# Unit 0's operands and weight blocks in the order of its products, and down rows kept in four places

**Trace summary.** How to read it: one execution, slowest core, us unless ns; L and a number is a source line. 1 busy time by engine, 2 the same in 40 slices (tenths; PEclk the granted TensorE clock), 3 DMA queues, 4 the chain that set the end, 5 groups by cost and what they waited for, 6 DMA issues and landing times.

```text
span 1525.4 us, 30598 instructions
## 1 busy us (share of the span) xinstructions
PE 1461.1 (96%) x12133; PEld 1205.1 (79%) x12164; DVE 1003.3 (66%) x1348; ACT 706.0 (46%) x1149; POOL 332.1 (22%) x390
## 2 busy tenths in 40 slices
PE   5797799999999999999999999999999999999997
PEld 3686687887878788887878788787878878787883
DVE  5587477676757667665766766575776757576566
ACT  5576464553534355353435434353544535354342
POOL 4476012121121212012121201212221122222000
PEclk9899899999999999999999999999999999999999
DMA  4274896656666565766555475665557566555623
GB/s 145 103 223 167 306 242 181 205 168 194 187 186 178 163 208 149 208 192 181 183 163 191 149 225 184 173 189 164 183 156 221 183 189 197 144 180 156 197 105 83
DMA packets 175972, 274.57 MB, mean 180 GB/s; under 512 B 125296, under 2 KB 125872, under 8 KB 158448
## 3 DMA queue, kind: packets, MB, share of 16 engines
q1 hardware_dynamic: 175856, 272.83, 59.3%
HBM read 215.78 MB, written 27.39 MB: 159 GB/s over the span
## 4 chain that ended last, share of the span: by engine, by line
issue 70%; POOL 15%; PE 10%; DMA 2%; DVE 1%; ACT 1%; SPq 1%; POOLq 0%; DVEq 0%; ACTq 0%
PE banks L1201 7%; POOL xs L534 3%; PE banks L1328 2%; POOL ssum L526 2%; POOL ssum L528 2%; POOL ssum L518 1%; POOL rstd L485 1%; POOL xs L524 1%; POOL ssum L519 1%; POOL tmpw L509 1%; DMA wwin<-ws_scratch 1%; POOL stage L492 1%; POOL xs L521 1%; POOL tmpw L499 1%; PE banks L1392 0%
## 5 line engine op out<-in xcount | busy, mean ns | idle before, releaser
L1201 PE MATMUL banks<-hT,wwin 128*128 128x256 f16 x7680 | 871.7, 274 | 36.0 <-ACT ta L630 20.2
L1201 PEld LDWEIGHTS banks<-hT,wwin 128*128 128x128 f16 x7680 | 752.7, 98 | 130.7 <-issue 21.0
L1201 PE MATMUL banks<-hT,wres 128*128 128x256 f16 x3072 | 361.9, 275 | 3.9 <-DVE wres L859 3.9
L1201 PEld LDWEIGHTS banks<-hT,wres 128*128 128x128 f16 x3072 | 302.7, 99 | 44.0 <-DVE hT L1021 4.3
L880 DVE TENSOR_TENSOR tcd<-banks,tcd 128x512 f32<-128x512 f32 x128 | 88.5, 691 | 224.1 <-PE banks L1201 224.1
L910 DVE TENSOR_TENSOR runmax<-tcd,runmax 128x1024 f32<-128x1024 f32 x112 | 141.1, 1260 | 112.6 <-ACT tcd L656 112.6
L1328 PE MATMUL banks<-tern,q 128*128 128x512 bf16 x930 | 210.5, 379 | 1.6
L630 ACT COPY ta<-banks 128x512 f32<-128x512 f32 x128 | 74.9, 585 | 218.1 <-PE banks L1201 218.1
L1328 PEld LDWEIGHTS banks<-tern,q 128*128 128x128 bf16 x960 | 93.9, 98 | 103.4
L919 DVE TENSOR_TENSOR h<-h,banks 128x1024 f32<-128x1024 f32 x128 | 154.8, 1211 | 0.0
L665 ACT ACTIVATE tcd<-tcd,unscale 128x512 f32<-128x512 f32 x128 | 92.4, 722 | 133.9 <-DVE tcd L880 132.3
(11 more groups left out here) (111 smaller groups left out, 859.5 us busy)
## 6 DMA issues: line engine op xcount, KB each, us to landing
wwin<-ws_scratch SPq DMA_DIRECT2D x120, 1280.0 KB, 5.7
xres<-in_x_dram SPq DMA_DIRECT2D x68, 256.0 KB, 7.1
out_dram<-xres SPq DMA_DIRECT2D x128, 128.0 KB, 2.4
xin<-in_x_dram SPq DMA_DIRECT2D x60, 256.0 KB, 4.1
ws_scratch<-wwin SPq DMA_DIRECT2D x8, 1280.0 KB, 7.4
stage<-in_L_cond_up_w_dram SPq DMA_DIRECT2D x16, 512.0 KB, 5.3
sc<-scale_scratch SPq DMA_DIRECT2D x60, 128.0 KB, 3.7
q<-in_L_cond_down_w_dram SPq DMA_DIRECT2D x5, 1024.0 KB, 8.2
```

Of the source, the lines that this page charges most:

```text
L1201: last = pe.matmul(ps[:, jj * TH:(jj + 1) * TH], wtile(u, w, w_part, jj, k), hT[:, par, a, a_part, k, :], start=fresh and first, stop=jj = ...
```

**Timings so far.**

| what | before |
|---|---|
| time, median of three runs (1527.66 to 1530.12) | 1527.86 us |
| the profiled execution's own time | 1527.22 us |
| its span in the profile | 1525.4 us |
| PE busy | 1461.1 us, 96% |
| PEld / DVE / ACT / POOL busy | 1205.1 / 1003.3 / 706.0 / 332.1 us |
| PE busy in 0 to 20, 20 to 40, 40 to 60, 60 to 80 us | 10.29, 11.74, 13.82, 17.12 us |
| PE busy in 80 to 100, 100 to 120, 120 to 140 us | 19.94, 16.99, 18.39 us |
| PE busy in 140 to 160, 160 to 180, 180 to 200 us | 15.58, 9.56, 18.98 us |
| DVE busy in 80 to 100, 100 to 120, 120 to 140 us | 17.52, 15.28, 16.96 us |
| PE busy in 300 to 400 us | 99.89 us |

**Reference program.**

```python
scale = cond @ norm_w.T + 1.0
ms = jnp.mean(x * x, axis=-1, keepdims=True)
h = x * (scale[:, None, :] * jax.lax.rsqrt(ms + EPS))
u = h @ up_w.T                                   # 512 -> 2 * 2048
val, gate = jnp.split(u, 2, axis=-1)
h = val * jax.nn.gelu(gate, approximate=False)
hq = act_quant(h)                                # per token, to 127 steps of its largest magnitude
wq = weight_quant(down_w)                        # scale 1 / mean(|down_w|), rounded, clipped to -1, 0, 1
y = hq @ wq.T                                    # 2048 -> 512
return y + x
```

**Patch.** In group 0, unit 0's operands and blocks are interleaved on VectorE and ScalarE in the order in which its products use them. Its fourth sum S4 and the low halves of S1 and S4 go to GpSimd, and the scaling of its gate half goes to ScalarE. Unit 0 runs its T3 product ahead of its T2 product, and the turns of weight blocks behind the products of units 0 and 1 are spread differently. The preparation of group 1's operands moves from units 1 to 2 to units 2 to 4. The down rows go to four places, are loaded from unit 2 on, and are summed in halves into a scratch tile, so that three of the four stay for the rounding; only tile 0 is loaded a second time. The first x rows are loaded ahead of the norm weights.

The core of the diff:

```diff
         stage_flat = stage[:, :, :, :, :].rearrange("p s j h d -> p (s j h d)")
-        raw = [stage_flat[:, 0:FF], stage_flat[:, FF:2 * FF], rawsum[:, 1, :]]
+        rows_q = q[:, :].bitcast(F32).rearrange("p (s f) -> p s f", s=2)
+        rows = [rows_q[:, 0, :], rows_q[:, 1, :], tern[:, NF * D // 2:NF * D].bitcast(F32), stage_flat[:, 0:FF]]
+        raw = [stage_flat[:, FF:2 * FF]] + rows[1:]
+        ROUND_ORDER = (2, 3, 1, 0)
         vb = tmpw[:, :, :, :].rearrange("p s j n -> p (s j n)")[:, 0:FF // 2].bitcast(BF16)
...
+            def load_down(t):
+                sp.dma_start(rows[t], downw_t[t]).then_inc(rows_loaded[t], 16)
...
+            load_rows(xres[:, 0, :, :], 0, 0, x0_loaded[0])
             sp.dma_start(nw, norm_w.rearrange("(k p) c -> p k c", p=P)).then_inc(nw_loaded, 16)
             sp.dma_start(cnd, cond).then_inc(nw_loaded, 16)
-            load_rows(xres[:, 0, :, :], 0, 0, x0_loaded[0])
             load_rows(xres[:, 1, :, :], 0, 1, x0_loaded[1])
...
             for c in range(NU):
-                if c in (2, 6):
+                if c in (3, 6):
                     turn_first(1, c // 4, 1)
-                if c in (3, 7):
-                    turn_sums(1, c // 4, 1)
-                    load_x(1 + c // 7, 1 - c // 7)
+                if c in (4, 7):
+                    turn_sums(1, c // 6, 1)
+                    load_x(1 + c // 6, 1 - c // 6)
                 if c + 3 < NU:
                     sp.wait_ge(wT_ready, 7 * (c + 2))
                     load_stage(c + 3)
-                if c in (4, 5):
-                    sp.dma_start(rawsum[:, c - 4, :], downw_t[c - 4]).then_inc(rawsum_loaded[c - 4], 16)
-                if c == 6:
-                    sp.wait_ge(asum_ready, 1)
-                    sp.dma_start(rawsum[:, 0, :], downw_t[2]).then_inc(rawsum_loaded[0], 16)
+                if c in (2, 3, 5):
+                    load_down(min(c - 2, 2))
+                if c == 5:
+                    sp.wait_ge(wT_ready, 7 * (c + 2))
+                    load_down(3)
                 if c + 1 < NU:
                     store_weights(c + 1)
-            sp.wait_ge(asum_ready, 2)
-            sp.dma_start(rawsum[:, 1, :], downw_t[3]).then_inc(rawsum_loaded[1], 16)
...
-            sp.wait_ge(asum_ready, KD)
             sp.wait_ge(wT_ready, 7 * NU)
-            load_raw(0)
+            sp.dma_start(raw[0], downw_t[0]).then_inc(raw_loaded, 16)
             for u in range(NU):
                 load_weights(NU + u, u)
-                if u == 0:
-                    load_raw(1)
-                    load_raw(2)
                 if u in (2, 3, 4):
                     turn_down(u - 2)
                 if u == 2:
-                    load_raw(3)
...
-            scale_gate(0)
             make_t(0)
-            for idx, k in enumerate((S2, S3, S1, S4)):
-                pool.wait_ge(his0_ready, idx + 1)
-                pool.tensor_tensor(hT[:, 0, k, 1, :, :], sf[:, k - S3, :, :], hT[:, 0, k, 0, :, :],
-                                   ALU.subtract).then_inc(los0_ready, 1)
+            pool.wait_ge(his0_ready, 2)
+            pool.tensor_tensor(hT[:, 0, S1, 1, :, :], sf[:, S1 - S3, :, :], hT[:, 0, S1, 0, :, :],
+                               ALU.subtract).then_inc(losp0_ready, 1)
+            pool.wait_ge(s0_ready, 3)
+            pool.tensor_tensor(sf[:, S4 - S3, :, :], af[:, 2:4, 0:TH], sf[:, S2 - S3, :, :],
+                               ALU.subtract).then_inc(s4_ready, 1)
             scale_gate(1)
+            pool.wait_ge(his0_ready, 4)
+            pool.tensor_tensor(hT[:, 0, S4, 1, :, :], sf[:, S4 - S3, :, :], hT[:, 0, S4, 0, :, :],
+                               ALU.subtract).then_inc(losp0_ready, 1)
             make_t(1)
-            rms(2, 0)
             for c in range(NU):
+                if c == 2:
+                    rms(2, 0)
                 if c + 2 < NU:
                     scale_gate(c + 2)
                     make_t(c + 2)
-                if c in (1, 5):
+                if c == 5:
+                    rms(3, 2)
+                if c in (2, 5):
                     split_rows(1, c // 4)
-                if c in (2, 6):
+                if c in (3, 6):
                     split_sums(1, c // 4)
-                if c == 4:
-                    rms(3, 2)
...
-            def sum_magnitudes(t):
-                act.wait_ge(rawsum_loaded[t % 2], 16 * (t // 2 + 1))
-                w = rawsum[:, t % 2, :]
-                act.activation(w, w, ACT.Abs, accum_out=asum[:, t:t + 1]).then_inc(asum_ready, 1)
+            def sum_magnitudes(t, half):
+                i = 2 * t + half
+                if half == 0:
+                    act.wait_ge(rows_loaded[t], 16)
+                if i == 0:
+                    act.wait_ge(wsum1_ready, 2 * NU)
+                else:
+                    act.wait_ge(asum_ready, i)
+                w = rows[t][:, half * (FF // 2):(half + 1) * (FF // 2)].rearrange("p (j n) -> p j n", j=2)
+                act.activation(wjunk, w, ACT.Abs, accum_out=asum[:, i:i + 1]).then_inc(asum_ready, 1)
+
...
                     act.activation(w, w, ACT.Copy, scale=rstd[:, at:at + 1]).then_inc(xn_ready, 1)
             sum_rows(0, 0)
             sum_rows(0, 1)
+            act.wait_ge(winv_ready, 1)
+            w = stage[:, 0, :, 1, :]
+            act.activation(w, w, ACT.Copy, scale=winv[:, 0, 1:2]).then_inc(wgate_scaled, 1)
+
+            def high_operand(k):
+                act.copy(hT[:, 0, k, 0, :, :], first_rows[k]).then_inc(hi0_ready, 1)
+
+            def high_sum(k):
+                if k == S4:
+                    act.wait_ge(s4_ready, 1)
+                else:
+                    act.wait_ge(s0_ready, (S3, S1, S2).index(k) + 1)
+                act.copy(hT[:, 0, k, 0, :, :], sf[:, k - S3, :, :]).then_inc(his0_ready, 1)
+
+            first_rows = {A11: af[:, 0:2, 0:TH], A12: af[:, 2:4, 0:TH], A22: af[:, 2:4, TH:NT]}
+
+            weight_high(0, 0)
+            act.wait_ge(hs_ready, TG)
+            high_operand(A11)
+            high_operand(A12)
+            weight_high(0, 1)
+            weight_high(0, 2)
+            high_sum(S3)
+            high_operand(A22)
+            high_sum(S1)
+            weight_high(0, 3)
+            copy_p1(0, 0)
+            weight_high(0, 4)
+            high_sum(S2)
+            sum_rows(1, 0)
+            copy_p7(0, 0)
+            weight_high(0, 5)
+            sum_rows(1, 1)
+            high_sum(S4)
+            weight_high(0, 6)
             output_scale(0)
-            act.wait_ge(hs_ready, TG)
-            for k in (A11, A12, A22):
-                src = {A11: af[:, 0:2, 0:TH], A12: af[:, 2:4, 0:TH], A22: af[:, 2:4, TH:NT]}[k]
-                act.copy(hT[:, 0, k, 0, :, :], src).then_inc(hi0_ready, 1)
-            weight_high(0, 0)
-            weight_high(0, 1)
-            act.wait_ge(s0_ready, 4)
-            for k in (S2, S3, S1, S4):
-                act.copy(hT[:, 0, k, 0, :, :], sf[:, k - S3, :, :]).then_inc(his0_ready, 1)
-            for i in range(2, 7):
-                weight_high(0, i)
-            sum_rows(1, 0)
-            sum_rows(1, 1)
+            copy_u2(0, 0)
+            weight_high(1, 0)
             output_scale(1)
-
-
-            copy_p1(0, 0)
-            copy_u2(0, 0)
-            copy_p7(0, 0)
-            weight_high(1, 0)
             gelu2(0, 0)
             weight_high(1, 1)
...
                     output_scale(c + 2)
-                if c in (2, 6):
+                if c in (3, 6):
                     high_sums(1, c // 4)
-                if c == 5:
-                    high_rows(1, 1)
-                if c == 6:
-                    sum_magnitudes(0)
+                if c in (2, 5):
+                    high_rows(1, c // 4)
                 if c == 7:
-                    sum_magnitudes(3)
+                    sum_magnitudes(2, 1)
+                    sum_magnitudes(3, 0)
+                    sum_magnitudes(3, 1)
             magnitude(0, NU - 1)
...
+            s3f, s1f, s2f = (sf[:, s, :, :] for s in range(3))
+            scale_first(0)
+            scale_first(1)
+            row_scales(0)
+            scale_first(2)
+            scale_first(3)
             dve.wait_ge(hs_ready, TG)
-            s3f, s1f, s2f, s4f = (sf[:, s, :, :] for s in range(4))
-            first_a = {A11: af[:, 0:2, 0:TH], A12: af[:, 2:4, 0:TH], A22: af[:, 2:4, TH:NT],
-                       S3: s3f, S1: s1f, S2: s2f, S4: s4f}
-
             dve.tensor_tensor(s3f, af[:, 0:2, 0:TH], af[:, 0:2, TH:NT], ALU.subtract).then_inc(s0_ready, 1)
+            low_operand(A11)
+            weight_low(0, 0)
             dve.tensor_tensor(s1f, af[:, 0:2, TH:NT], af[:, 2:4, TH:NT], ALU.add).then_inc(s0_ready, 1)
+            low_operand(A12)
+            weight_low(0, 1)
+            low_sum(S3)
+            weight_low(0, 2)
             dve.wait_ge(s0_ready, 2)
             dve.tensor_tensor(s2f, s1f, af[:, 0:2, 0:TH], ALU.subtract).then_inc(s0_ready, 1)
-            dve.wait_ge(s0_ready, 3)
```

(188 more changed lines are left out.)

15 lines of the change are left out of this document (7 added, 8 removed).

**Outcome.** The kernel now needs 1.3% less time.

The changed kernel takes 1509.45 us (median of four runs, 1507.35 to 1510.15) against 1528.2 us before in the same session: a ratio of 0.9873, with a 95% interval of 0.9856 to 0.9890. Its median is 18.75 us lower. The profiled execution took 1509.19 us, its span is 1507.1 us.

A forecast was written before the change was run, and what follows sets the result against it. PE was taken as the bound from 300 us on, so only the first 190 us, with 46.6 us idle in 0 to 180, could move. 10 - 3 + 4 + 2 = 13 us gave 1515 us, range 1507 to 1522.

The forecast's parts named there:

- the gain by the end of unit 1: Group 0, units 0 and 1: 10 us gained, from an earlier first product and unit 1's 6.18 us wait behind row scaling.
- the gain at the seam: Seam to group 1: about 4 us of PE's 10.44 us wait and about 2 us of the 3.81 ahead of unit 7.
- Where the time can move: Whole kernel: only the first 190 us can move; from 300 us on PE is busy 99.89 of every 100 us.
- Unit 0's start: Unit 0's first product: starts near 23 us instead of 27.02, with one sum and two low halves ahead of it.
- What the moved rows cost: Units 2 to 4: the moved row work comes back, VectorE busy 17.52 of 20 us at 80 to 100; 3 us off.
- The way to slower that the prediction named: Units 2 to 5: nearly full VectorE and GpSimd stall block turns, reload as late; near 1532 us, chance of slower 0.03.
- the late down row: Seam to group 1: last row's wait goes, unit 0's reload lands near 168.5 us; about 4 of 10.44 us gained.
- the first sum: Ahead of unit 7 at 151.07 us: the 3.81 us wait holds one down-row sum, which moves earlier; about 2 us.
- four waits of 20.2 us: PE's waits for the copy behind the down rows: four such waits hold 20.2 us, the 10.44 us one among them.

**Why the prediction came out as it did.**

The time fell by 18.75 us, from 1528.2 to 1509.45, where 13 us had been forecast. The main cause is that TensorE waits less in group 0, the stage in which the weight blocks are made, and at the seam to group 1. Up to the third product of group 1's first unit it stood idle for 36.3 us instead of 46.6, and its matmuls, with fewer long waits among them, ran 6.2 us faster, at a mean granted clock of 0.94 instead of 0.92. The groups behind that changed by under 2 us. Kernels with parts of the change add up so, counted from the first three runs of the kernel before:

| step | time, us | gain, us |
|---|---|---|
| before | 1527.86 | |
| down rows in four places, summed in halves | 1517.61 | 10.25 |
| and group 1's row work moved to units 2 to 4 | 1513.63 | 3.98 |
| and unit 1's turns and lists | 1509.02 | 4.61 |
| and unit 0's own order (the second pair's norms still ahead of unit 7's blocks) | 1502.90 | 6.12 |
| and the second pair's norms behind unit 7's blocks: the change | 1509.45 | -6.55 |

The times are medians of different sessions, in which the kernel before lay at 1527.86 to 1529.93 us, so the first gain may be 2 us larger. The time hides misses in opposite ways: the gain by the end of unit 1 and the gain at the seam were larger than forecast, and a loss was not in the sum at all. Without this loss the kernel took 1502.90 us, below the forecast range of 1507 to 1522 us. So it is in part luck that the time lay within the range.

- **Where the time can move.** The prediction took the change to act in the first 190 us alone. Nearly so: the lead is 16.4 us at the third product of group 1's first unit, and 1.9 us more came behind that, for a reason that was not looked for. (That TensorE is busy for 99.89 of every 100 us held for 300 to 400 us; from 400 to 1500 us it was 1094.17 of 1100, or 99.5.)
- **Unit 0's start.** It was forecast near 23 us, since one sum in place of four stands ahead of the first product's low halves; it was 23.75, against 27.02 before.
- **The gain by the end of unit 1.** Forecast 10 us, about what unit 0's earlier start and the 6.18 us wait behind the row scaling in unit 1 make together; measured 17.8 (unit 2 starts at 55.95 us, not 73.73). This term was mis-sized. The wait was read rightly: with that row work alone moved, unit 2 started at 66.53 us, 7.2 us earlier. The prediction did not see that ScalarE stood at the row maxima of unit 3's weights, still under way from memory (2.59 us idle in the kernel before), with unit 1's gelu and unit 2's blocks behind it in its list. Moving these maxima, and the scaling that follows them on VectorE, behind the work that was ready, with the row work and down rows already changed, shortened unit 1 from 20.4 to 15.9 us and the kernel by 4.75 us. In steps, unit 1 took 26.4 us before, 20.3 with the row work moved, 15.9 with the maxima later, 14.1 with all of its turns and lists changed, and 13.6 in the changed kernel; the other 5.0 us of the lead were won in unit 0. The wait of ScalarE in the kernel before:

```profile
66.93 1.06 ACT L615 ACTIVATE tern<-stage 128x1024 bf16<-128x1024 f32 x1 [2.59 <-DMA stage<-in_L_cond_up_w_dram]
```

- **What the moved rows cost.** Forecast 3 us in units 2 to 4; the lead fell from 17.8 to 14.1 us by unit 4, and with the row work alone moved from 7.2 to 4.0. This held.
- **The missing term.** The prediction had no term for the second pair of rows. The change put their norms behind unit 7's blocks in GpSimd's list, and TensorE waited 9.25 us in unit 6 through VectorE and ScalarE. With that one line put back ahead of unit 7's blocks the kernel took 1502.90 us: the place costs 6.55 us. The way to slower that the prediction named, VectorE and GpSimd too full for the moved rows, is not what happened, and GpSimd was not nearly full: in the kernel before it was busy for 11.05 of 20 us at 100 to 120 us. In the changed kernel it stood idle for 7.42 us just before unit 7's blocks and could have made the norms, which take 1.3 us, in that time.
- **The seam to group 1.** Forecast 4 us for the late down row and 2 for the first sum, measured 10.25 in the time and 10.2 across the seam in the trace with the down rows changed alone. The mechanism was right: the wait for the last row went, and the reload of unit 0's blocks ends last. (Of the four waits of 20.2 us that the prediction counted together, one of 4.32 us lies in unit 0 and has nothing to do with down rows.) The wait ahead of unit 7's third product fell by 2.45 us, near the 2 that were forecast. The size of the other term was off: the wait of 10.44 us fell by 6.08, not 4. The prediction had the reload land near 168.5 us, and with the down rows changed alone the product that needs it started at 164.19. With the late down row and the store close behind it, the turn of group 1's sums had held SyncE's queue for 8.50 us; with the rows loaded early it took 1.99. So the reload was issued at 156.78 us in place of 164.15, with unit 6 even 1.9 us later than before. And TensorE, which now stood idle for 1.36 us ahead of it instead of 3.81, ran unit 7's 60 matmuls in 6.71 us rather than 8.38.

The clock's part is seen in the granted clock. Behind the 9.25 us wait in the changed kernel TensorE runs 12 matmuls in 2.72 us at a granted clock of 0.50, where 1.47 us is usual; over 120 to 140 us the mean is 0.74, and with the norms early it is 1.00:

```profile
120.00:140.00 20.00, 17.78 (x160) 15.68 (x161) 13.88 (x18) 15.85 (x29) 12.01 (x11) 1.00 0.61 190
```

That line is the kernel with the norms early (busy time of PE, weight loads, DVE, ACT and POOL, then the clock): 160 matmuls in 17.78 us, against 92 in 12.47 with the norms late. The Trainium skill's page TensorE: Matmul & The Clock Gate, Part 1, tells of two levels, 1.2 and 2.4 GHz, and puts it so: "the default state is throttled, and activity releases the throttle". The trace agrees: 12 matmuls took 2.72 us at a granted clock of 0.50, behind 9.25 us without work, and 1.47 us at 1.00.

**What to carry to other kernels.**

Where each engine works through a fixed list, read a wait to its head: ask what the waiting engine is itself waiting for, and whether ready work stands behind that entry. Moving one unit's row maxima, which still waited for memory, and the scaling that depends on them behind work that was ready gave 4.75 us here, and moving three tiny operations ahead of a long block of work gave 6.55. When work is moved to a later unit, its short first steps (squares, norms, scales) need their place checked on every engine, and when a load is taken out of a shared queue, look at what stands behind it: here the next reload was issued 7.4 us earlier.

**What the runs showed of the hardware beyond that.**

VectorE's sums of two on-chip operands (128 x 512) took 1.44 to 1.76 us in the kernel before while GpSimd made unit 0's blocks, but the same form took 0.68 us in the changed kernel at 28.44 us, when GpSimd was idle (two others there that GpSimd overlapped took 1.06 and 1.15 us):

```profile
19.21 1.44 DVE L1013 TENSOR_TENSOR h<-h 128x512 f32<-128x512 f32 x1
20.57 1.76 DVE L1014 TENSOR_TENSOR h<-h 128x512 f32<-128x512 f32 x1
```

```profile
28.44 0.68 DVE L1072 TENSOR_TENSOR h<-h 128x512 f32<-128x512 f32 x1
```

The Trainium skill's page SBUF — State Buffer, section Who interferes with whom, says that a VectorE instruction with two SBUF inputs contends with a GpSimd instruction that reads SBUF. The trace agrees in kind: 0.68 us alone, 1.06 to 1.76 beside it. So taking sums off VectorE before the first product was worth more than their 0.68 us each; that this shortens unit 0 by itself was argued from the rows and not tried alone.
